# Tanh written back into PSUM, and modulation and scan on VectorE done from there

## The chip, the cores and the metric

One core of a Trainium2 chip. The metric is device microseconds for one execution. The inputs are a batch of 8 rows of 256 tokens with 128 channels, all in fp32.

## The reference

Four blocks follow each other, each added to x. The first one is where the change lies. Cut to what matters:

```python
ctx   = causal_ema(x, tau_ctx)                              # h[t] = a*h[t-1] + x[t]
wg    = sigmoid(concat([x, ctx]) @ Wg.T + bg)
gated = x * wg
h1    = gelu(x @ Wn1.T + bn1)
mod   = 0.5 + sigmoid(h1 @ Wn2.T + bn2)                     # 8 numbers a token
traces = vmap(lambda tau, m: causal_ema(gated * m, tau))    # 8 scans
temporal = sum_d traces[d] * softmax(blend)[d]
gate  = sigmoid(temporal @ Wtemp.T + btemp)
soma  = gelu(x @ Wsoma.T + bsoma)
x = x + layernorm(soma * gate @ Wout.T) * gamma + beta
x = x + w0 * expert_ffn(x) + w1 * shared_ffn(x)             # 512 wide, an expert by label
x = x + lora(x) + emb                                       # by language
x = x + masked_softmax(tanh(x @ W1 + b1) @ v) @ x / count   # attention pooling
```

## The kernel before

The work is a pipeline of five steps over the 8 batch rows, written by hand for every engine. In stage s, each engine runs one body that interleaves the steps of five batch rows: **head** (row s: ctx, gate, h1, the eight modulated scans), **tail** (row s-1: temporal gate, Wout, layer norm, transposed x1), **ffn** (row s-2: eight up chunks of a gated network, four shared and four of the expert, with their down products), **attn** (row s-3: mixing the two networks, the language product, scores) and **pool** (row s-4: softmax, pooling, store). Stages 0 to 3 and 8 to 11 are unrolled, stages 4 to 7 are a loop on the engines (`pipeline`, lines 67 to 86). The order of instructions on each engine is the order of the code; engines meet only by semaphores, and each engine works in order.

The eight scans of a head go in four rounds r of two. A round is: TensorE writes 128x512 products into a PSUM bank (`mods` of TensorE, line 587, called mods(r) below), ScalarE takes the tanh of the bank into the SBUF tile `tmod` (line 436), VectorE computes `gm` = (tmod + 2) * gated from two SBUF tiles (`modulate`, line 774) and scans along time over two SBUF tiles, alpha_t and gm, into `trace` (`scan`, line 784). GpSimd multiplies the traces of rounds 0 and 1 by blend weights and adds them (lines 335 to 363); TensorE takes those of rounds 2 and 3 itself (line 623).

The bank of a round is given by `mod_ps`:

```python
def mod_ps(n, r):
    return (pPool if early(n) and r % 2 else pHead)[:, :].rearrange("p (d t) -> p d t", d=2)
```

`early(n)` holds for heads 0 to 3, which alternate pHead and pPool. In heads 4 to 7, the loop's, pPool is used by the pool step, and all four rounds use pHead. pHead also takes the h1 and soma products (lines 599 and 600) at the start of a stage and the gate's product wg (lines 637 and 638). As written before, TensorE may write the next round into a bank once the tanh has read it (semaphore mod_act), and h1 of the next head once all four tanh are done.

Around this: an up chunk k (up(k), lines 559 to 561) is six matmuls into one of three banks pL; ScalarE takes a gelu of one half of it and VectorE the product with the other half (hid(k), line 766), which frees the bank; down(k) (line 574) multiplies hid(k) into pAcc. The first up chunk of a row also waits for x1lo, which GpSimd computes at the end of its stage (line 368). `gated` (line 829), the normed tile (line 860), the x1 sum (line 867), the tanh of the attention (line 491) and its product tv (line 851) are small operations of VectorE and ScalarE with both inputs in SBUF or with results in SBUF. At the start of a stage TensorE issues h1, soma, up(0) to up(2), then the transposes into pPool (line 612), the temporal gate (lines 620 and 623) and the rest.

Of the kernel before, what the change touches and what calls it, by code (L numbers as in the profile page):

```python
# [5 lines left out]
P = 128  # L6
B, T, E = 8, 256, 128
# [81 lines left out]
def build(nc, xT_d, x_d, l0_d, vec_d, swi_d, swog_d, exp_d, lora_d, emb_d, label_d, out_d):  # L89
    with ExitStack() as ctx:  # L90
# [50 lines left out]
        twg = sb("twg", [P, T])  # L141
        gated = sb("gated", [P, T])
        tmod = sb("tmod", [P, D, T])
        gm = sb("gm", [P, D, T])
# [9 lines left out]
        normed = sb("normed", [P, TC, E])  # L154
# [22 lines left out]
        th = sb("th", [P, TC, A])  # L177
# [21 lines left out]
        s_ps = pAtt[:, 0:T]  # L199
        exT_ps = pPool[:, :].rearrange("p (c t) -> p c t", c=TC)  # L200
# [182 lines left out]
        def _(act):  # L383
# [50 lines left out]
            def mods(n, r):  # L434
                act.wait_ge(mod_mm, n * RND + r + 1)
                act.activation(tmod[:, 2 * r:2 * r + 2], mod_ps(n, r), ACT.Tanh, scale=0.5).then_inc(mod_act, 1)  # L436
# [7 lines left out]
            def body(head, tail, ffn, attn, pool):  # L444
# [69 lines left out]
        def _(pe):  # L514
# [61 lines left out]
            def mods(n, r):  # L576

                if r == 0:
# [130 lines left out]
        def _(dve):  # L709
# [58 lines left out]
            def modulate(n, r):  # L768

                two = slice(2 * r, 2 * r + 2)  # L770
# [3 lines left out]
                dve.scalar_tensor_tensor(out=gm[:, two], in0=tmod[:, two], scalar=2.0,  # L774
                                         in1=gated[:].unsqueeze(1).to_broadcast([P, 2, T]), op0=ALU.add, op1=ALU.mult).then_inc(gm_done, 1)

            def scan(n, r):
# [6 lines left out]
                dve.tensor_tensor_scan(trace[:, two].rearrange(flat), alpha_t[:, two].rearrange(flat), gm[:, two].rearrange(flat),  # L784
# [7 lines left out]
            def body(head, tail, ffn, attn, pool):  # L792
# [42 lines left out]
                if head is not None:  # L835
                    modulate(head, 0)
                if ffn is not None:
# [4 lines left out]
                if head is not None:  # L842
                    scan(head, 0)
                if attn is not None:
                    dve.wait_ge(xz_mm, attn + 1)
                    dve.tensor_tensor(at_batch(x3z, attn), xz_ps, lang[:, XZ:LANG].unsqueeze(1).to_broadcast([P, TC, XZ]), ALU.add).then_inc(x3z_done, 1)
                if head is not None:
                    modulate(head, 1)
                if attn is not None:
                    dve.wait_ge(th_done, attn + 1)  # L850
                    dve.tensor_tensor(tv[:], th[:], vec[:, V_V:V_V + A].unsqueeze(1).to_broadcast([P, TC, A]), ALU.mult).then_inc(tv_done, 1)  # L851
                if ffn is not None:
                    hidden(ffn, 4)
# [3 lines left out]
                if tail is not None:  # L857
                    dve.wait_ge(rstd_done, tail + 1)
                    for c in range(TC):
                        dve.scalar_tensor_tensor(out=normed[:, c], in0=out_ps[:, c], scalar=rstd[:, c:c + 1], in1=vec[:, V_GAMMA:V_GAMMA + E],  # L860
                                                 op0=ALU.mult, op1=ALU.mult).then_inc(norm_done, 1)
                if head is not None:
                    scan(head, 1)
                if tail is not None:
                    dve.wait_ge(norm_done, (tail + 1) * TC)
                    dve.wait_ge(xb_done, tail + 1)
                    dve.tensor_tensor(x1[:], normed[:], xb[:], ALU.add).then_inc(x1_done, 1)
                if ffn is not None:
                    hidden(ffn, 5)
                    hidden(ffn, 6)  # L870
# [5 lines left out]
                if ffn is not None:  # L876
                    hidden(ffn, 7)
                if attn is not None:
                    mask_scores(attn, 1)
                if head is not None:  # L880
                    modulate(head, 2)
                    modulate(head, 3)
                    scan(head, 2)
                    scan(head, 3)
                if pool is not None:
# [64 lines left out]
```

## Time and profile before

| what | us |
|---|---|
| median of 3 runs (208.64 to 211.16) | 208.97 |
| the profiled execution | 211.08 |
| its span, from first to last instruction | 209.3 |
| busy in the span: TensorE | 171.0 |
| busy: VectorE | 162.4 |
| busy: GpSimd | 132.6 |
| busy: ScalarE | 118.7 |

In the profile PE is TensorE's matmuls and PEld its weight loads, DVE is VectorE, ACT ScalarE, POOL GpSimd; DVEq is VectorE's own queue. A row of a timeline has the start, the duration, the engine, the line of the kernel, the operation, what it writes and reads, and in brackets how long the engine had been idle and what ended that. Rows of one engine may overlap a little, as the next instruction starts before the last results of the one ahead are written; the time an operation costs its engine is therefore the distance between starts. The chain of waits follows the work that ended last back through what released it.

### The profile page before, as it was taken

What the parts mean: (1) busy time and instruction counts of PE and PEld (TensorE: products, weight loads), DVE (VectorE), ACT (ScalarE), POOL (GpSimd) and SP (SyncE); (2) the same over time, 40 slices, a digit from 0 to 9 for tenths busy, and PEclk for the clock granted to TensorE, in tenths of its full rate; (3) what the DMA queues carried; (4) which work ended last, traced back from release to release, by engine and by line L of the source; (5) the groups of instructions that cost most, each with busy time, mean ns of one, the idle gap of its engine ahead of it and who ended that gap; (6) DMA issues with size and microseconds to landing.
All of it is one profiled execution on the core that took longest, in us unless ns stands there. A gap on an engine that the chain in (4) does not pass through costs nothing.

```text
span 209.3 us, 3602 instructions
## 1 busy us (share of the span) xinstructions
PE 171.0 (82%) x1024; PEld 150.6 (72%) x1024; DVE 162.4 (78%) x348; ACT 118.7 (57%) x299; POOL 132.6 (63%) x133
## 2 busy tenths in 40 slices
PE   5379993799579969997799779977897679999653
PEld 5257882699559958796589668966896569999433
DVE  1929969926994999899969996999699947557341
ACT  4523442608473759585948594859485726684330
POOL 8946939954995697489737974797479905141000
PEclk9999998569999999999999999999999999999955
DMA  7990000000330033004300420043004210430200
GB/s 177 360 327 36 0 3 0 0 0 3 132 105 0 0 132 105 0 0 132 102 25 0 132 100 25 0 132 100 25 0 132 100 28 5 178 78 31 75 25 25
DMA packets 8893, 14.81 MB, mean 71 GB/s; under 512 B 802, under 2 KB 4770, under 8 KB 8882
## 3 DMA queue, kind: packets, MB, share of 16 engines
q1 hardware_dynamic: 8706, 14.48, 21.5%
q10 hardware_dynamic: 176, 0.20, 0.3%
q8 instruction: 5, 0.08, 0.2%
q14 instruction: 6, 0.05, 0.1%
HBM read 10.21 MB, written 1.05 MB: 54 GB/s over the span
## 4 chain that ended last, share of the span: by engine, by line
PE 37%; DVE 33%; issue 13%; POOL 9%; ACT 4%; DVEq 2%; DMA 2%; POOLq 0%
DVE gm L774 8%; PE pTail L623 7%; DVE trace L784 5%; DVE hid L766 4%; PE pL L559 3%; PE pL L561 3%; POOL mix L338 3%; PE pL L560 3%; PE pPool L612 2%; PE pL L531 2%; POOL mix L335 2%; PE pHead L637 2%; PE pAcc L574 2%; DVE tv L851 2%; PE pPool L675 2%
## 5 line engine op out<-in xcount | busy, mean ns | idle before, releaser
L326 POOL TENSOR_TENSOR ewi_lo<-ew,ewi_hi 128x256 fp32r<-128x256 f32 x32 | 28.1, 879 | 36.3 <-ACT ewi_hi L432 35.4
L784 DVE TENSOR_TENSOR_SCAN trace<-alpha_t,gm 128x512 f32<-128x512 f32 x32 | 46.6, 1476 | 0.1
L425 ACT ACTIVATE gact<-pL 128x256 f32<-128x256 f32 x64 | 22.9, 385 | 16.3 <-PE pL L561 16.3
L774 DVE SCALAR_TENSOR_TENSOR gm<-tmod,gated 128x512 f32<-128x512 f32 x32 | 29.6, 942 | 2.9 <-ACT tmod L436 2.9
L766 DVE TENSOR_TENSOR hid<-gact,pL 128x256 f32<-128x256 f32 x64 | 25.5, 411 | 1.1 <-ACT gact L425 1.1
L559 PE MATMUL pL<-x1hi,swi_hi 128*128 128x256 f32 (+1 forms) x64 | 20.6, 321 | 5.1 <-POOL x1lo L368 5.1
L335 POOL TENSOR_TENSOR mix<-trace,blend 128x512 f32<-128x512 f32 x16 | 18.6, 1166 | 4.2 <-DVE trace L784 4.2
L338 POOL TENSOR_TENSOR mix<-mix 128x256 f32<-128x256 f32 x16 | 19.7, 1233 | 1.3
L559 PE MATMUL pL<-x1hi,ewi_hi 128*128 128x256 f32 (+1 forms) x64 | 19.3, 301 | 0.9 <-POOL ewi_lo L326 0.9
L560 PE MATMUL pL<-x1lo,swi_hi 128*128 128x256 f32 (+1 forms) x64 | 18.8, 293 | 0.0
L561 PE MATMUL pL<-x1hi,swi_lo 128*128 128x256 f32 (+1 forms) x64 | 18.8, 293 | 0.0
L457 ACT ACTIVATE tgate<-pTail,halfb 128x256 f32<-128x256 f32 x8 | 3.8, 474 | 26.1 <-PE pTail L623 26.1
L559 PEld LDWEIGHTS pL<-x1hi,swi_hi 128*128 128x128 f32 x64 | 12.9, 201 | 7.9 <-POOL x1lo L368 4.7
L561 PE MATMUL pL<-x1hi,ewi_lo 128*128 128x256 f32 (+1 forms) x64 | 18.0, 282 | 0.0
L560 PE MATMUL pL<-x1lo,ewi_hi 128*128 128x256 f32 (+1 forms) x64 | 18.0, 281 | 0.0
L436 ACT ACTIVATE tmod<-pHead 128x512 f32<-128x512 f32 x24 | 14.4, 600 | 6.0 <-PE pHead L587 6.0
L574 PE MATMUL pAcc<-hid,swog 128*128 128x256 f32 x64 | 17.6, 379 | 0.0
L623 PE MATMUL pTail<-trace,wtd 128*128 128x256 f32 x64 | 15.2, 381 | 0.5 <-DVE trace L784 0.5
L574 PE MATMUL pAcc<-hid,ewo 128*128 128x256 f32 x64 | 15.1, 379 | 0.0
L356 POOL TENSOR_TENSOR rstd<-vare,mhalf 128x2 f32<-128x2 f32 x8 | 11.5, 1441 | 4.2 <-DVE vare L841 3.5
L623 PEld LDWEIGHTS pTail<-trace,wtd 128*128 128x128 f32 x64 | 12.2, 192 | 2.6 <-DVE trace L784 0.9
L432 ACT ACTIVATE ewi_hi<-ew 128x256 fp32r<-128x256 f32 x32 | 13.4, 418 | 0.0
(136 smaller groups left out, 477.2 us busy)
## 6 DMA issues: line engine op xcount, KB each, us to landing
ew<-in_experts SPq DMA_DIRECT2D x8, 512.0 KB, 3.6
mask<-masktab SPq DMA_DIRECT2D x8, 257.0 KB, 2.3
ewo<-in_experts SPq DMA_DIRECT2D x8, 256.0 KB, 2.7
lang<-langtab SPq DMA_DIRECT2D x8, 160.0 KB, 2.9
out<-res SPq DMA_DIRECT2D x8, 128.0 KB, 1.8
xT<-in_xT SPq DMA_DIRECT2D x1, 896.0 KB, 7.5
swi<-in_swi SPq DMA_DIRECT2D x1, 512.0 KB, 6.1
swog<-in_swog SPq DMA_DIRECT2D x1, 384.0 KB, 5.4
```

The lines of the kernel that those rows point to most:

```text
L326: pool.tensor_tensor(lo, w, hi.bitcast(F32), ALU.subtract).then_inc(ew_lo, 1)
L335: pool.tensor_tensor(mix[:, 2 * r:2 * r + 2], trace[:, 2 * r:2 * r + 2], blend[:, 2 * r:2 * r + 2].unsqueeze(2).to_broadcast([P, 2, T]), A ...
L338: pool.tensor_tensor(mix[:, 2 * r], mix[:, 2 * r], mix[:, 2 * r + 1], ALU.add).then_inc(mix_done, 1)
L425: act.activation(gact[:, k % NB], pL[k % NB][:, 0], ACT.Gelu_apprx_tanh).then_inc(gelu_done, 1)
L559: pe.matmul(o, whi[:, a, f], x1hi[:, tokens(n)], start=True, stop=False)
L560: pe.matmul(o, whi[:, a, f], x1lo[:, tokens(n)], start=False, stop=False)
L561: mm = pe.matmul(o, wlo[:, a, f], x1hi[:, tokens(n)], start=False, stop=True)
L574: pe.matmul(pAcc[:, k // FC], wo[:, k % FC], hid[:, k], start=k % FC == 0, stop=k % FC == FC - 1).then_inc(down_mm, 1)
L623: mm = pe.matmul(gate_ps, wtd[:, i], trace[:, 4 + i], start=False, stop=i == 3)
L766: dve.tensor_tensor(hid[:, k], gact[:, k % NB], pL[k % NB][:, 1], ALU.mult).then_inc(hid_done, 1)
L774: dve.scalar_tensor_tensor(out=gm[:, two], in0=tmod[:, two], scalar=2.0, in1=gated[:].unsqueeze(1).to_broadcast([P, 2, T]), op0=ALU.add, o ...
L784: dve.tensor_tensor_scan(trace[:, two].rearrange(flat), alpha_t[:, two].rearrange(flat), gm[:, two].rearrange(flat), 0.0, ALU.mult, ALU.ad ...
```

## The change

The tanh of a round is written back into the bank that it was read from; modulate works in that bank, in place; the scan reads it there. The SBUF tiles tmod and gm go. The gate's tanh goes back into pHead as well, and the normed tile and the attention's tanh into PSUM. TensorE's waits move accordingly: a bank is free only when the scan has read it. The order of TensorE, ScalarE and GpSimd is unchanged; VectorE's body is reordered so that each modulation is followed at once by its scan.

```diff
         x3z = sb("x3z", [P, B, TC, XZ])
-        th = sb("th", [P, TC, A])
...
+        th_ps = pAtt[:, 448:448 + TC * A].rearrange("p (c a) -> p c a", c=TC)
...
             def mods(n, r):
                 act.wait_ge(mod_mm, n * RND + r + 1)
-                act.activation(tmod[:, 2 * r:2 * r + 2], mod_ps(n, r), ACT.Tanh, scale=0.5).then_inc(mod_act, 1)
+                act.activation(mod_ps(n, r), mod_ps(n, r), ACT.Tanh, scale=0.5).then_inc(mod_act, 1)
...
-                    act.activation(twg[:], wg_ps, ACT.Tanh, bias=halfb[:, 0:1], scale=0.5).then_inc(wg_act, 1)
+                    act.activation(wg_ps, wg_ps, ACT.Tanh, bias=halfb[:, 0:1], scale=0.5).then_inc(wg_act, 1)
...
-                    act.activation(th[:], at_batch(x3z, attn)[:, :, E:XZ], ACT.Tanh).then_inc(th_done, 1)
+                    act.activation(th_ps, at_batch(x3z, attn)[:, :, E:XZ], ACT.Tanh).then_inc(th_done, 1)
...
                     pe.wait_ge(h1_split, n + 1)
...
-                    pe.wait_ge(wg_act, n + 1)
+                    pe.wait_ge(gated_done, n + 1)
                 elif r > 1 or not early(n):
-                    pe.wait_ge(mod_act, n * RND + r - int(early(n)))
+                    pe.wait_ge(scan_done, n * RND + r - int(early(n)))
...
                     if not first(head):
-                        pe.wait_ge(mod_act, head * RND)
+                        pe.wait_ge(scan_done, head * RND)
                     pe.matmul(h1_ps, l0w[:, L0_N1:L0_N1 + 96], xT[:, tokens(head)], start=True, stop=True)
...
-                dve.scalar_tensor_tensor(out=gm[:, two], in0=tmod[:, two], scalar=2.0,
+                dve.scalar_tensor_tensor(out=mod_ps(n, r), in0=mod_ps(n, r), scalar=2.0,
                                          in1=gated[:].unsqueeze(1).to_broadcast([P, 2, T]), op0=ALU.add, op1=ALU.mult).then_inc(gm_done, 1)
...
-                dve.tensor_tensor_scan(trace[:, two].rearrange(flat), alpha_t[:, two].rearrange(flat), gm[:, two].rearrange(flat),
+                dve.tensor_tensor_scan(trace[:, two].rearrange(flat), alpha_t[:, two].rearrange(flat), mod_ps(n, r).rearrange(flat),
...
-                    dve.scalar_tensor_tensor(out=gated[:], in0=twg[:], scalar=1.0, in1=xT[:, tokens(head)],
+                    dve.scalar_tensor_tensor(out=gated[:], in0=wg_ps, scalar=1.0, in1=xT[:, tokens(head)],
...
-                    dve.tensor_tensor(tv[:], th[:], vec[:, V_V:V_V + A].unsqueeze(1).to_broadcast([P, TC, A]), ALU.mult).then_inc(tv_done, 1)
+                    dve.tensor_tensor(tv[:], th_ps, vec[:, V_V:V_V + A].unsqueeze(1).to_broadcast([P, TC, A]), ALU.mult).then_inc(tv_done, 1)
...
-                        dve.scalar_tensor_tensor(out=normed[:, c], in0=out_ps[:, c], scalar=rstd[:, c:c + 1], in1=vec[:, V_GAMMA:V_GAMMA + E],
+                        dve.scalar_tensor_tensor(out=out_ps[:, c], in0=out_ps[:, c], scalar=rstd[:, c:c + 1], in1=vec[:, V_GAMMA:V_GAMMA + E],
...
-                    dve.tensor_tensor(x1[:], normed[:], xb[:], ALU.add).then_inc(x1_done, 1)
+                    dve.tensor_tensor(x1[:], out_ps, xb[:], ALU.add).then_inc(x1_done, 1)
```

VectorE's body from the x2 product on, before: modulate(0), hid(3), vare, scan(0), x3z, modulate(1), tv, hid(4), score, normed, scan(1), x1, hid(5), hid(6), count, mask(0), hid(7), mask(1), modulate(2), modulate(3), scan(2), scan(3), pooled result. After: modulate(0), scan(0), hid(3), vare, x3z, hid(4), modulate(1), scan(1), tv, normed, score, x1, modulate(2), scan(2), hid(5), count, mask(0), hid(6), mask(1), modulate(3), scan(3), hid(7), pooled result.

On VectorE, the end of the loop's body, before (nsm is a mask, gm a modulation, trace a scan, res the pooled result; "waits" names the semaphores):

```order
L789 ISA nmax 128x1
L771 REGISTER_ALU
L774 SCALAR_TENSOR_TENSOR gm<-tmod,gated 128x512 [waits mod_act]
L771 REGISTER_ALU
L774 SCALAR_TENSOR_TENSOR gm<-tmod,gated 128x512 [waits mod_act]
L784 SCALAR_TENSOR_TENSOR trace<-alpha_t,gm 128x512 [waits gate_mm,gm_done]
L784 SCALAR_TENSOR_TENSOR trace<-alpha_t,gm 128x512 [waits gm_done]
L890 ISA [waits rden_done,pool_mm]
```

and after, where the tile of modulation and scan is pHead:

```order
L784 ISA nmax 128x1
L766 REGISTER_ALU
L769 SCALAR_TENSOR_TENSOR pHead<-pHead,gated 128x512 [waits mod_act]
L779 SCALAR_TENSOR_TENSOR trace<-alpha_t,pHead 128x512 [waits gm_done]
L761 REGISTER_ALU
L762 TENSOR_TENSOR hid<-gact,pL 128x256 [waits gelu_done]
L885 ISA [waits rden_done,pool_mm]
```

One pair of modulation and scan has gone forward, and the product hid(7) now stands between scan(3) and the pooled result.

On TensorE, the start of the loop's body, from the branch to the first up chunk, before and after in one piece of each (pHead<-xT,l0w is h1 and soma, pL<-x1hi the up chunk):

```order
L599 ISA [waits mod_act]
L599 MATMUL pHead<-xT,l0w 96x256
L600 MATMUL pHead<-xT,l0w 128x256
L546 REGISTER_ALU
L554 ISA [waits x1_lo]
L559 ISA [waits hid_done]
```

```order
L595 ISA [waits scan_done]
L595 MATMUL pHead<-xT,l0w 96x256
L596 MATMUL pHead<-xT,l0w 128x256
L542 REGISTER_ALU
L550 ISA [waits x1_lo]
L555 ISA [waits hid_done]
```

The order is the same; the semaphore in front of h1 is the scan's.

On TensorE, the second round mods(1) in the loop's body with what stands behind it (pAtt<-lang,x2T is the language product xz, pAcc<-hid a down product), before and after:

```order
L587 MATMUL pHead<-h1s,n2w 128x256 [waits mod_act]
L587 MATMUL pHead<-h1s,n2w 128x256
L660 REGISTER_ALU [waits x2_done]
L662 MATMUL pAtt<-lang,x2T 128x160 [waits ld_lang]
L662 MATMUL pAtt<-lang,x2T 128x160
L574 MATMUL pAcc<-hid,swog 128x256 [waits x2_done,hid_done]
```

```order
L583 MATMUL pHead<-h1s,n2w 128x256 [waits scan_done]
L583 MATMUL pHead<-h1s,n2w 128x256
L656 REGISTER_ALU [waits x2_done]
L658 MATMUL pAtt<-lang,x2T 128x160 [waits ld_lang]
L658 MATMUL pAtt<-lang,x2T 128x160
L570 MATMUL pAcc<-hid,swog 128x256 [waits x2_done,hid_done]
```

Here too only the semaphore differs: the products behind it are those of other batch rows.

## Rows read from the trace of the kernel before

**Rows 1.** Windows: stretch, length, busy PE, PEld, DVE, ACT, POOL, clock, DMA share, GB/s.

```profile
104.91:125.98 21.07, 18.32 (x120) 16.41 (x121) 19.08 (x43) 14.60 (x37) 15.43 (x14) 1.00 0.19 64
```

**Rows 2.** Chain of waits at the loop stage's end: start, us, engine, line.

```profile
118.68 0.41 DVE hid L766
...
120.36 2.27 DVE gm L774 x2
...
123.17 0.04 DVEq L83
...
124.00 0.24 issue
...
124.24 1.19 DVE trace L784
```

**Rows 3.** Timeline, TensorE, same stage: start, us, operation, idle before.

```profile
110.17 0.48 PE L587 MATMUL pHead<-h1s,n2w 98*128 98x256 f32 x2
...
112.15 0.71 PE L662 MATMUL pAtt<-lang,x2T 128*128 128x160 f32 x4
...
120.92 0.59 PE L599 MATMUL pHead<-xT,l0w 128*96 x2
...
122.32 0.38 PE L559 MATMUL pL<-x1hi,swi_hi 128*128 x1 [0.38 <-POOL x1lo L368]
...
124.43 0.28 PE L561 MATMUL pL<-x1hi,swi_lo 128*128 x1
```

**Rows 4.** All instructions of a line: ns shortest/median/longest, first and last start.

```profile
L774 DVE SCALAR_TENSOR_TENSOR gm<-tmod,gated x32: 660/692/1522, 15.2 to 163.6; 128x512 f32<-128x512 f32 x32
...
L784 DVE TENSOR_TENSOR_SCAN trace<-alpha_t,gm x32: 1190/1376/1944, 15.9 to 166.4; 128x512 f32<-128x512 f32 x32
...
L766 DVE TENSOR_TENSOR hid<-gact,pL x64: 405/409/424, 42.8 to 192.3; 128x256 f32<-128x256 f32 x64
```

**Rows 5.** Timeline, VectorE, same loop stage.

```profile
110.25 0.88 DVE L829 SCALAR_TENSOR_TENSOR gated<-twg,xT 128x256 f32<-128x256 f32 x1
...
111.44 0.68 DVE L774 SCALAR_TENSOR_TENSOR gm<-tmod,gated 128x512 f32<-128x512 f32 x1
...
112.65 1.21 DVE L784 TENSOR_TENSOR_SCAN trace<-alpha_t,gm 128x512 f32<-128x512 f32 x1
```

**Rows 6.** Timeline, VectorE, stage 8, where GpSimd is idle.

```profile
177.26 0.60 DVE L860 SCALAR_TENSOR_TENSOR normed<-pTail,rstd,vec 128x128 f32<-128x128 f32 x2
...
177.89 0.42 DVE L867 TENSOR_TENSOR x<-normed,xb 128x256 f32<-128x256 f32 x1
```

**Rows 7.** Timeline, VectorE and then TensorE, stages 0 and 1.

```profile
15.18 0.69 DVE L774 SCALAR_TENSOR_TENSOR gm<-tmod,gated 128x512 f32<-128x512 f32 x1 [1.12 <-ACT tmod L436]
...
15.90 1.22 DVE L784 TENSOR_TENSOR_SCAN trace<-alpha_t,gm 128x512 f32<-128x512 f32 x1
...
31.23 1.22 DVE L784 TENSOR_TENSOR_SCAN trace<-alpha_t,gm 128x512 f32<-128x512 f32 x1
...
21.80 1.06 PE L599 MATMUL pHead<-xT,l0w 128*96 128x256 f32 x2
...
35.90 0.69 PE L692 MATMUL pTail<-ident,x 128*128 128x128 f32 x2 [3.50 <-DVE x L867]
...
36.38 1.06 PE L599 MATMUL pHead<-xT,l0w 128*96 128x256 f32 x2
...
40.66 0.58 PE L559 MATMUL pL<-x1hi,swi_hi 128*128 128x256 f32 x1 [1.09 <-POOL x1lo L368]
```

**Rows 8.** Timeline, ScalarE, the loop stage.

```profile
109.25 0.47 ACT L466 ACTIVATE twg<-pHead,halfb 128x256 f32<-128x256 f32 x1
...
110.69 0.60 ACT L436 ACTIVATE tmod<-pHead 128x512 f32<-128x512 f32 x1 [0.30 <-PE pHead L587]
```

**Rows 9.** Windows of stages 1 and 2, columns as in rows 1.

```profile
34.00:36.00 2.00, 0.10 (x1) 0.10 (x2) 2.00 (x3) 0.00 (x0) 1.96 (x2) 0.79 0.00 0
...
44.00:46.00 2.00, 2.00 (x10) 1.82 (x9) 0.00 (x0) 0.00 (x0) 0.82 (x2) 0.65 0.00 0
```

More of the change, by code:

```diff
@@ L153, in build @@
         rstd = sb("rstd", [P, TC])
-        normed = sb("normed", [P, TC, E])
         xb = sb("xb", [P, TC, E])
@@ L768, in modulate @@
             def modulate(n, r):
-                two = slice(2 * r, 2 * r + 2)
                 dve.wait_ge(mod_act, n * RND + r + 1)
@@ L836, in body @@
                     modulate(head, 0)
+                    scan(head, 0)
                 if ffn is not None:
@@ L841, in body @@
                     dve.tensor_scalar(vare[:], var[:], LN_EPS, None, ALU.add).then_inc(vare_done, 1)
-                if head is not None:
-                    scan(head, 0)
                 if attn is not None:
@@ L846, in body @@
                     dve.tensor_tensor(at_batch(x3z, attn), xz_ps, lang[:, XZ:LANG].unsqueeze(1).to_broadcast([P, TC, XZ]), ALU.add).then_inc(x3z_done, 1)
+                if ffn is not None:
+                    hidden(ffn, 4)
                 if head is not None:
                     modulate(head, 1)
+                    scan(head, 1)
                 if attn is not None:
                     dve.wait_ge(th_done, attn + 1)
-                    dve.tensor_tensor(tv[:], th[:], vec[:, V_V:V_V + A].unsqueeze(1).to_broadcast([P, TC, A]), ALU.mult).then_inc(tv_done, 1)
-                if ffn is not None:
-                    hidden(ffn, 4)
+                    dve.tensor_tensor(tv[:], th_ps, vec[:, V_V:V_V + A].unsqueeze(1).to_broadcast([P, TC, A]), ALU.mult).then_inc(tv_done, 1)
+                if tail is not None:
+                    dve.wait_ge(rstd_done, tail + 1)
+                    for c in range(TC):
+                        dve.scalar_tensor_tensor(out=out_ps[:, c], in0=out_ps[:, c], scalar=rstd[:, c:c + 1], in1=vec[:, V_GAMMA:V_GAMMA + E],
+                                                 op0=ALU.mult, op1=ALU.mult).then_inc(norm_done, 1)
                 if attn is not None:
@@ L857, in body @@
                 if tail is not None:
-                    dve.wait_ge(rstd_done, tail + 1)
-                    for c in range(TC):
-                        dve.scalar_tensor_tensor(out=normed[:, c], in0=out_ps[:, c], scalar=rstd[:, c:c + 1], in1=vec[:, V_GAMMA:V_GAMMA + E],
[L861 to L864, printed above, removed]
                     dve.wait_ge(norm_done, (tail + 1) * TC)
                     dve.wait_ge(xb_done, tail + 1)
-                    dve.tensor_tensor(x1[:], normed[:], xb[:], ALU.add).then_inc(x1_done, 1)
+                    dve.tensor_tensor(x1[:], out_ps, xb[:], ALU.add).then_inc(x1_done, 1)
+                if head is not None:
+                    modulate(head, 2)
+                    scan(head, 2)
                 if ffn is not None:
                     hidden(ffn, 5)
-                    hidden(ffn, 6)
                 if attn is not None:
@@ L876, in body @@
                 if ffn is not None:
-                    hidden(ffn, 7)
+                    hidden(ffn, 6)
                 if attn is not None:
@@ L880, in body @@
                 if head is not None:
-                    modulate(head, 2)
                     modulate(head, 3)
-                    scan(head, 2)
                     scan(head, 3)
+                if ffn is not None:
+                    hidden(ffn, 7)
                 if pool is not None:
```

3 lines of the change are left out of this document (removed).

## Prediction

> **What bounds the kernel now.** I read the windows by stage first. A loop stage, counted from the transposes into pPool at 104.91 to the next at 125.98, takes 21.07 us, with VectorE busy for 19.08 and TensorE for 18.32 [rows 1]: two engines that are both nearly full. Then the chain of waits, to see which of them ends last. At a stage's end it runs on VectorE: the last two modulations from 120.36, then two scans, the second at 124.24 for 1.19, so until 125.43 [rows 2]; two small products (0.51) and the transposes at 125.98 follow. TensorE waits there for VectorE. It had already used that time, though: the h1 and soma products of the next batch row ran from 120.92 and the first three up chunks from 122.32 to 124.7 [rows 3], while scans 2 and 3 were still going. That overlap is what the change touches.
>
> Next, the shortest, median and longest of one operation. Modulations take 660, 692 and 1522 ns and scans 1190, 1376 and 1944, while the 64 hid products, which have one operand in PSUM, take 405 to 424 [rows 4]. So operations with two SBUF inputs are stretched at times, and those with one operand in PSUM are not.
>
> **What it takes away.** Modulate, scan, gated, tv and the x1 sum each lose one SBUF input. In a loop stage the last two modulations take 2.27 together, against a clean row of 0.68, and the scan that starts after them at 122.63 takes 1.61, against 1.21 [rows 2, 5]; gated's row is 0.88 against 0.42 for a clean product of its size [rows 5, 6]. With the x1 sum, tv and the handovers I put this at 3.0 us of VectorE time a stage, an estimate from these rows, and count it as gone.
>
> **What it adds.** The tile that the scan reads is now the matmul's own bank. So mods(r) waits for scan(r-1) rather than for tanh(r-1), in heads 4 to 7, where all four rounds use pHead; heads 0 to 3 alternate two banks and wait for scan(r-2). mods(0) waits for gated. And h1 of the next head waits for all four scans. Behind each of these stand, in TensorE's order, the up and down products of another batch row. VectorE's own order also puts the product hid(7) behind scan(3); down(7) waits for it, and h1 stands behind down(7).
>
> I worked one loop stage, on the clock of before from 104.91. Costs: a modulation 0.69, or 0.72 from its start to that of the scan that needs it (15.18 to 15.90 [rows 7]); a scan 1.2; two normed and the wait behind them 0.63, x1 0.42 [rows 6]; hid, count, mask, hid, mask 1.5 (118.68 to 120.36, less 0.2 for a clean count [rows 2]); from a matmul round's start to its tanh 0.52 (110.17 to 110.69), a tanh 0.60 [rows 3, 8]; 0.03 or 0.04 for each handover.
> - Up to xsh nothing changes. gated starts at 110.25 as before [rows 5], but ends at 110.67, clean. mods(0) waits for it: 110.71 instead of 110.17. tanh from 111.24 to 111.84; modulation 111.87; scan(0) 112.6 to 113.8. Before, it started at 112.65 [rows 5]: no loss yet, since two small operations that stood in front of it now stand behind.
> - mods(1) 113.84, then the xz product (0.71 [rows 3]), x3z, hid(4); modulation 115.53, scan(1) 116.25 to 117.45.
> - mods(2) 117.5, tanh to 118.6. Meanwhile VectorE does tv, normed, score and x1 (1.15). Modulation 118.63, scan(2) to 120.55.
> - mods(3) at 120.7, behind up(6), the pooled product, up(7) and down(2); tanh to 121.85. VectorE does hid(5), the count, both masks and hid(6) until 122.05; modulation, then scan(3) to 123.97.
> - hid(7) to 124.35, down(7) to 124.62, h1 and soma (2 x 0.43) to 125.48, three up chunks (122.32 to 124.43, the start of the last of 18 products [rows 3]; 2.15) to 127.63, transposes.
>
> That is 22.72 against 21.07, so **+1.65 a stage**. Scan(3) ends 1.4 us earlier than at 125.43, but 3.7 us of work that TensorE mostly did beside the scans now lies behind them. Without the 3.0 us taken from VectorE the stage would be up to 4.6 longer.
>
> Terms over the program:
> - Stages 3 to 6: 4 x 1.65 = 6.6.
> - Stage 2 has no x3z, masks or count in its tail, 1.2 less: 0.45.
> - Stage 7 is followed by no h1 (0.86 less): 0.8.
> - Stages 0 and 1. In stage 0 scan(0) ends at 15.18 + 0.36 (gated in front) + 1.94 = 17.48, and three rounds of 1.9 follow, to 23.2. h1, which ran from 21.80 [rows 7], comes 1.1 to 1.4 later. In stage 1 gated costs 0.36 more, so scan(0), which ended at 32.45, ends at 33.9 [rows 7]; three more rounds of 1.9 with vare, normed and x1 between them (1.2) end at 40.8. h1, soma and the warm-up products follow, 3.0 as they ran from 36.38, at the low clock; so up(0) starts at 43.8 instead of 40.66 [rows 7]. That is +3.1 if the clock returns at the same distance behind up(0), and about +1.75 if it returns as soon after 40.8 as it did after 40.66, in the slice from 44 to 46 [rows 9]. I take 2.4.
> - The turn of the loop. VectorE's queue spends 0.83 (123.17 to 124.00 [rows 2]) on branches and what else it has to do there. TensorE's turn lies behind a backlog of down products; in the changed kernel it starts only when hid(7) lets down(7) go. No row shows its price: between 0 and 0.83, I take 0.4, at three turns 1.2.
>
> Sum: 6.6 + 0.45 + 0.8 + 2.4 + 1.2 = **+11.45 us**. The profiled execution took 211.08 (span 209.3 and 1.8 around it), so the same execution would take 222.5. The median of the runs shown is 208.97, 2.1 below it; carried over to that, 220.4.
>
> **Costs that no row shows.** No row of before has VectorE or ScalarE writing into PSUM, or a scan reading it. Bounds for a tanh: 0.47 (the row of half its width) to 1.2 (twice its own row, if reading and writing one bank take turns [rows 8]). For a modulation: 0.60 to 1.52, its longest. For a scan: 1.13 to 1.94, its longest. I take 0.60, 0.69 and 1.2, because the hid rows at 405 to 424 [rows 4] with a PSUM operand are no longer than a clean SBUF sum of the same size (0.42 [rows 6]). Each 0.1 on one of these is 0.4 a stage, 3.2 in all. The attention's tanh and normed in PSUM lie beside this chain; I cost them at nothing, and at 0.1 to 0.2 a stage if the writes are dear.
>
> The hid rows show no price for a PSUM operand. The Trainium skill, in VectorE: DVE Perf Modes, under The TRN2 errata, gives VectorE a fixed 120 cycles on an operation from PSUM against 58 from SBUF. By that, as an estimate from the page, eight chained operations a stage are 0.5 us longer and the time is about 224. The trace does not agree, by the 405 to 424 above.
>
> **Rivals.**
> - In-place steps dearer: read and write of one bank get in each other's way. Tanh and modulation 0.15 longer each is 1.2 a stage over seven stages: 229. Nothing in the rows speaks for it, and nothing excludes it.
> - The clock falls. It did while TensorE stood idle for 3.50 us before 35.90 [rows 7]: mean 0.79 in the slice from 34 [rows 9], and 0.5 behind it. The new stalls are about 2.2 us, twice a stage. At half the clock h1, soma and three up chunks, 3.0 us, take 3.0 more; at four boundaries: 232.
> - In-place steps cheaper: tanh at 0.47 and modulation at 0.60, 0.9 a stage over seven stages, and TensorE's loop turn free: 220.4 - 6.3 - 1.2 = 213, at the edge of no change.
> - VectorE's freed 3.0 us decides: faster. If TensorE's new waits fall where it has nothing else to do, the four loop stages each shrink by 3.0: 197. The 19.08 of 21.07 busy [rows 1] speaks for it. The schedule above speaks against it: four rounds of 3.1 to 3.7 us through one bank, then 3.7 us of TensorE work, leave no room. The Trainium skill (SBUF — State Buffer, Who interferes with whom) says that a VectorE instruction with at most one SBUF input does not contend with GpSimd. By that the 3.0 us are really freed, as the even hid rows show, and this rival has its supply.
>
> **How the numbers follow.** Forecast 0.60 (214 to 226, from +-0.7 us a stage); dearer steps 0.14; falling clock 0.07; cheaper steps 0.12; VectorE decides 0.07. About 2% is what a measurement of this kernel tells from no change, so from 204.8 to 213.2 counts as the same: most of the cheaper case and a little of the forecast's lower edge, 0.14. Faster 0.07, slower 0.79. The range 211 to 229 leaves out the faster case, the falling clock and the far end of dearer steps.
>
> **What would show it.** Right: modulations near 0.69 and scans near 1.2 throughout, with no long ones; loop stages near 22.7; TensorE's idle time before mods and before h1 put down to the scan, and before down(7) to hid(7). Wrong: h1 starting with no wait; loop stages under 21; modulations or tanh rows over 0.8; a granted clock under 0.95 inside the loop.

## The result, and the profile after

The changed kernel takes 223.86 us in the median of ten runs (223.03 to 226.34), the kernel before, measured beside it, 211.07 (208.03 to 212.15, ten runs): a ratio of 1.071, 95% interval 1.064 to 1.078. It is slower. The profiled execution took 225.05 with a span of 223.2; that of before took 211.08 with a span of 209.3, so the shift to be explained is 13.97 us, where the sum had 11.45.

First, what the operations themselves cost now. One line's instructions, ns shortest/median/longest, first and last start; these answer to [rows 4, 8]:

```profile
L769 DVE SCALAR_TENSOR_TENSOR pHead<-pHead,gated x24: 689/699/700, 15.0 to 178.5; 128x512 f32<-128x512 f32 x24
L779 DVE TENSOR_TENSOR_SCAN trace<-alpha_t,pHead x24: 1219/1220/1221, 15.8 to 179.2; 128x512 f32<-128x512 f32 x24
L432 ACT ACTIVATE pHead<-pHead x24: 553/582/582, 14.4 to 177.8; 128x512 f32<-128x512 f32 x24
L762 DVE TENSOR_TENSOR hid<-gact,pL x64: 394/410/423, 45.8 to 207.0; 128x256 f32<-128x256 f32 x64
L824 DVE SCALAR_TENSOR_TENSOR gated<-pHead,xT x8: 411/414/425, 13.1 to 166.4; 128x256 f32<-128x256 f32 x8
```

The stretching is gone: the scan's longest is 1221 where it was 1944, the modulation's 700 where it was 1522. The eight of each in pPool read much the same (tanh 582 to 607). So the relief was real, and reading and writing one bank cost nothing that shows. Yet the stages are longer. Windows from transposes to transposes (stretch, length, busy PE, PEld, DVE, ACT, POOL, clock, DMA share, GB/s), to be held against [rows 1]:

```profile
88.25:113.07 24.82, 20.18 (x122) 17.99 (x121) 16.13 (x41) 14.27 (x37) 10.17 (x15) 0.93 0.18 54
113.07:136.36 23.29, 18.56 (x123) 16.33 (x122) 15.91 (x41) 14.74 (x37) 10.72 (x15) 1.00 0.18 58
136.36:161.14 24.78, 20.11 (x122) 17.93 (x121) 16.10 (x41) 14.70 (x37) 10.60 (x15) 0.93 0.17 54
161.14:183.44 22.30, 17.57 (x119) 15.68 (x117) 15.28 (x40) 13.70 (x35) 10.66 (x14) 1.00 0.15 49
```

In the second of them VectorE is busy for 15.91 in place of 19.08, GpSimd for 10.72 in place of 15.43, and yet the stage is longer. Counted the same way, the four stages before took 21.77, 21.07, 21.07 and 21.65, so these are 3.1, 2.2, 3.7 and 0.7 longer. Who waits is in the view of waits (us in total, times, longest):

```profile
PEld pHead L583 <- DVE trace L779: 17.7, 10, 2.4
PEld pAcc L570 <- DVE hid L762: 11.4, 8, 2.2
...
PE pHead L583 <- DVE trace L779: 14.6, 9, 2.0
PE pAcc L570 <- DVE hid L762: 8.3, 7, 1.8
PE pHead L595 <- DVE trace L779: 3.6, 2, 2.7
PE pHead L583 <- DVE gated L824: 3.3, 7, 1.1
```

All four waits are ones that the change made: mods for a scan, down(7) for hid(7), h1 for the last scan, mods(0) for gated. The wait of h1 for the scan shows twice only, ahead of the loop; in the loop h1 comes right behind down(7). VectorE's timeline in the stage from 113.07, where the clock is 1.00 (answers to [rows 5]):

```profile
118.35 0.41 DVE L824 SCALAR_TENSOR_TENSOR gated<-pHead,xT 128x256 f32<-128x256 f32 x1
...
120.03 0.70 DVE L769 SCALAR_TENSOR_TENSOR pHead<-pHead,gated 128x512 f32<-128x512 f32 x1 [0.88 <-ACT pHead L432]
120.77 1.22 DVE L779 TENSOR_TENSOR_SCAN trace<-alpha_t,pHead 128x512 f32<-128x512 f32 x1
...
123.25 0.49 DVE L840 TENSOR_TENSOR x3z<-pAtt,lang 128x320 f32 x1 [0.87 <-PE pAtt L658]
...
123.98 0.69 DVE L769 SCALAR_TENSOR_TENSOR pHead<-pHead,gated 128x512 f32<-128x512 f32 x1
...
127.13 0.70 DVE L769 SCALAR_TENSOR_TENSOR pHead<-pHead,gated 128x512 f32<-128x512 f32 x1
...
130.40 0.69 DVE L769 SCALAR_TENSOR_TENSOR pHead<-pHead,gated 128x512 f32<-128x512 f32 x1
131.13 1.22 DVE L779 TENSOR_TENSOR_SCAN trace<-alpha_t,pHead 128x512 f32<-128x512 f32 x1
132.27 0.40 DVE L762 TENSOR_TENSOR hid<-gact,pL 128x256 f32<-128x256 f32 x1
```

From one modulation to the next are 3.95, 3.15 and 3.27 us. The chain matmul, tanh, modulation, scan through one bank takes 3.1 of each and sets the pace. In the first, 0.8 more goes to x3z, which VectorE computes from the language product that TensorE issues behind mods(1), and to hid(4). VectorE's spare time falls inside this chain. Behind the last scan hid(7) goes first, and TensorE's timeline shows what waited for it, in the same stage; the two rows before it are the stalls in front of mods(1) and mods(2):

```profile
122.04 0.51 PE L583 MATMUL pHead<-h1s,n2w 98*128 98x256 f32 x2 [1.23 <-DVE trace L779]
125.98 0.50 PE L583 MATMUL pHead<-h1s,n2w 98*128 98x256 f32 x2 [2.03 <-DVE trace L779]
...
127.03 1.05 PE L671 MATMUL pPool<-x3z,exT 128*128 x8
...
132.72 0.70 PE L570 MATMUL pAcc<-hid,ewo 128*128 128x256 f32 x2 [1.08 <-DVE hid L762]
```

And the same place one stage earlier, with the windows there:

```profile
97.22 0.50 PE L583 MATMUL pHead<-h1s,n2w 98*128 98x256 f32 x2 [1.19 <-DVE trace L779]
101.17 0.51 PE L583 MATMUL pHead<-h1s,n2w 98*128 98x256 f32 x2 [2.03 <-DVE trace L779]
...
102.76 1.91 PE L671 MATMUL pPool<-x3z,exT 128*128 x8
```
```profile
101.00:102.00 1.00, 0.83 (x5) 0.84 (x6) 1.00 (x6) 0.28 (x1) 1.00 (x2) 0.76 0.78 250
102.00:105.00 3.00, 3.00 (x16) 3.00 (x16) 2.45 (x4) 0.97 (x3) 1.74 (x3) 0.51 0.32 124
105.00:106.00 1.00, 1.00 (x10) 0.97 (x8) 0.79 (x5) 0.17 (x1) 0.00 (x0) 1.00 0.00 0
```

The stalls have the same length in both stages, 1.2 and 2.03 us. In one of them the granted clock falls to half (1.2 in place of 2.4 GHz) for some 3 us after the second stall, and the eight products of L671 take 1.91 in place of 1.05; in the next it stays up. That is what makes the stages of 24.8 out of 23.3; the run with work in the stall, below, tests it.

Ahead of the loop the same waits show. In stage 1 h1 comes behind the fourth scan, and the clock, down already, is back later than in [rows 9]. TensorE's timeline and the windows:

```profile
40.78 1.17 PE L595 MATMUL pHead<-xT,l0w 128*96 128x256 f32 x2 [2.71 <-DVE trace L779]
```
```profile
44.00:46.00 2.00, 2.00 (x11) 2.00 (x10) 0.19 (x1) 1.35 (x2) 1.56 (x3) 0.50 0.00 0
46.00:48.00 2.00, 2.00 (x12) 1.93 (x12) 0.23 (x1) 0.00 (x0) 0.00 (x0) 0.77 0.00 0
```

h1 of batch row 2 starts at 40.78 where the working had the fourth scan's end at 40.8.

### The profile page after: what moved, and what is told of

Its sections match the earlier page's. It is cut to its first block, busy times and chain, and to the rows that moved or that the text cites. A ratio compares the mean times of both kernels' runs of the same rounds, so it can differ in the third digit from the quotient of the medians.

```text
span 223.2 us, 3602 instructions
## 1 busy us (share of the span) xinstructions
PE 175.9 (79%) x1024; PEld 153.5 (69%) x1024; DVE 135.5 (61%) x348; ACT 119.1 (53%) x299; POOL 96.1 (43%) x133
## 3 DMA queue, kind: packets, MB, share of 16 engines
HBM read 10.21 MB, written 1.05 MB: 50 GB/s over the span
## 4 chain that ended last, share of the span: by engine, by line
PE 51%; DVE 32%; issue 7%; ACT 6%; DMA 2%; DVEq 1%
DVE trace L779 11%; PE pTail L619 6%; DVE pHead L769 6%; PE pL L555 5%; PE pL L556 5%; PE pL L557 5%; PE pAcc L570 4%; PE pHead L583 4%; PE pPool L671 4%; DVE hid L762 4%; ACT pHead L432 3%; DVE pPool L769 2%; PE pHead L595 2%; PE pHead L633 2%; PE pAtt L658 2%
## 5 line engine op out<-in xcount | busy, mean ns | idle before, releaser
L322 POOL TENSOR_TENSOR ewi_lo<-ew,ewi_hi 128x256 fp32r<-128x256 f32 x32 | 23.4, 731 | 46.8 <-ACT ewi_hi L428 45.9
L779 DVE TENSOR_TENSOR_SCAN trace<-alpha_t,pHead 128x512 f32<-128x512 f32 x24 | 29.3, 1220 | 0.8
L432 ACT ACTIVATE pHead<-pHead 128x512 f32<-128x512 f32 x24 | 13.9, 581 | 26.5 <-PE pHead L583 26.5
L583 PE MATMUL pHead<-h1s,n2w 98*128 98x256 f32 x48 | 13.3, 362 | 18.1 <-DVE trace L779 14.6
L583 PEld LDWEIGHTS pHead<-h1s,n2w 98*128 98x128 f32 x48 | 8.3, 208 | 23.4 <-DVE trace L779 17.7
L570 PE MATMUL pAcc<-hid,ewo 128*128 128x256 f32 x64 | 17.2, 392 | 8.3 <-DVE hid L762 8.3
L769 DVE SCALAR_TENSOR_TENSOR pHead<-pHead,gated 128x512 f32<-128x512 f32 x24 | 16.7, 697 | 10.7 <-ACT pHead L432 10.3
L570 PEld LDWEIGHTS pAcc<-hid,ewo 128*128 128x128 f32 x64 | 11.5, 189 | 12.7 <-DVE hid L762 11.4
L331 POOL TENSOR_TENSOR mix<-trace,blend 128x512 f32<-128x512 f32 x16 | 16.7, 1042 | 3.8 <-DVE trace L779 3.8
L340 POOL TENSOR_TENSOR h1s<-h1f,zeros 96x256 fp32r<-96x256 f32 x8 | 6.9, 869 | 20.6 <-ACT h1f L445 20.6
L453 ACT ACTIVATE tgate<-pTail,halfb 128x256 f32<-128x256 f32 x8 | 3.8, 474 | 19.4 <-PE pTail L619 19.4
```

The costliest lines, as they stand in the source:

```text
L322: pool.tensor_tensor(lo, w, hi.bitcast(F32), ALU.subtract).then_inc(ew_lo, 1)
L432: act.activation(mod_ps(n, r), mod_ps(n, r), ACT.Tanh, scale=0.5).then_inc(mod_act, 1)
L570: pe.matmul(pAcc[:, k // FC], wo[:, k % FC], hid[:, k], start=k % FC == 0, stop=k % FC == FC - 1).then_inc(down_mm, 1)
L583: mm = pe.matmul(mod_ps(n, r)[:, i], n2w[0:98, d:d + 1].to_broadcast([98, P]), h1s[0:98], start=True, stop=True)
L769: dve.scalar_tensor_tensor(out=mod_ps(n, r), in0=mod_ps(n, r), scalar=2.0, in1=gated[:].unsqueeze(1).to_broadcast([P, 2, T]), op0=ALU.add, ...
```

## The experiments

Each ratio is against runs of the kernel before made beside it (medians 210.60, 209.96 and 209.39). Loop stages are counted from transposes to transposes. The name in brackets is the one by which the expectations call a run.

**VectorE's new order alone** (e1_order). The change's tiles go back to SBUF and TensorE's waits back to those of before; only VectorE's order is new.

```diff
-                    pe.wait_ge(gated_done, n + 1)
+                    pe.wait_ge(wg_act, n + 1)
...
-                    pe.wait_ge(scan_done, n * RND + r - int(early(n)))
+                    pe.wait_ge(mod_act, n * RND + r - int(early(n)))
...
-                act.activation(mod_ps(n, r), mod_ps(n, r), ACT.Tanh, scale=0.5)
+                act.activation(tmod[:, 2 * r:2 * r + 2], mod_ps(n, r), ACT.Tanh, scale=0.5)
```

> VectorE's new order alone: the tiles stay in SBUF and TensorE's waits stay those of before. If the order by itself closes the boundary between stages (hid(7) behind scan(3), down(7) behind hid(7), h1 behind down(7)), h1 and three up chunks move behind the scans as they do in the changed kernel, with the scans still stretched: 3.1 us a loop stage, a ratio to before of 1.07 to 1.10. If only the new waits on the scan cost, the ratio is 0.99 to 1.02.

Measured: 238.20, 238.82, 242.49 and 243.19 us (no interval was formed) against 210.60, so 1.13 to 1.15, more than either expectation had. The first three loop stages take 25.11, 25.26 and 26.52, VectorE busy for 19.4 to 19.8 of them, with a granted clock of 0.93, 0.93 and 0.87. TensorE's waits in the stage from 119.24:

```profile
133.06 0.69 PE L683 MATMUL pAtt<-ident,score 128*128 128x128 f32 x2 [2.75 <-DVE score L861]
140.87 0.70 PE L575 MATMUL pAcc<-hid,ewo 128*128 128x256 f32 x2 [2.42 <-DVE hid L767]
```

The order by itself, with data in SBUF, costs more than the whole change does: score stands behind scan(1), hid(7) behind scan(3), and the scans are still stretched.

**Order and waits, data through SBUF** (e2_waits_sbuf). As above with the new waits kept; it differs from the changed kernel in the place of the tiles alone.

> The changed order and the changed waits, but tanh, modulation and scan go through SBUF tiles as before, so that nothing is taken off VectorE. If the 3.0 us a stage of stretched operations are on the chain, loop stages come near 26 us and the ratio to before is 1.12 to 1.17. If the chain is one of handovers that the stretching does not touch, the ratio stays at the changed kernel's 1.06 to 1.08.

Measured: 251.65 us (251.16 to 253.06), 1.199 (1.190 to 1.208), above the 1.12 to 1.17 expected. Its scans, and two stages at full clock:

```profile
L784 DVE TENSOR_TENSOR_SCAN trace<-alpha_t,gm x32: 1224/1632/1945, 16.3 to 207.2; 128x512 f32<-128x512 f32 x32
```
```profile
130.59:157.57 26.98, 18.81 (x123) 16.27 (x121) 19.72 (x41) 15.21 (x37) 13.91 (x15) 1.00 0.15 50
157.57:184.54 26.97, 18.79 (x122) 16.26 (x121) 19.72 (x41) 14.71 (x37) 13.42 (x15) 1.00 0.16 50
```

With order and waits equal, PSUM is worth 26.98 - 23.29 = 3.7 us a stage and some 27 us in all. So the change does bring what it has to give, and loses more than that to its order and waits. With data in SBUF the order alone stands at 238 to 243 us, and the waits bring it to 251.65; no run parts the two with the scan's data in PSUM.

**hid(7) in front of modulation 3** (e3_hid7), in the changed kernel:

```diff
+                if ffn is not None:
+                    hidden(ffn, 7)
                 if head is not None:
                     modulate(head, 3)
                     scan(head, 3)
-                if ffn is not None:
-                    hidden(ffn, 7)
```

> The changed kernel with one line moved: hid(7) in front of modulate(3). If hid(7) and down(7) stand on the chain at the boundary, each stage from 2 to 7 gets 0.4 to 0.9 us back, the ratio to before is 1.04 to 1.055, and TensorE waits for the scan itself before h1. If h1's own wait for the scan is all there is, 1.06 to 1.08 as in the changed kernel.

Measured: 225.17 us (223.82 to 225.68), 1.072 (1.062 to 1.082): nothing gained in total. Its first three loop stages are alike now, 24.02, 24.03 and 24.03, and all four have the clock down (0.92 to 0.93):

```profile
87.13:111.15 24.02, 20.02 (x123) 18.05 (x121) 16.07 (x41) 13.38 (x36) 9.41 (x14) 0.93 0.18 56
111.15:135.18 24.03, 20.01 (x122) 18.05 (x121) 16.04 (x41) 14.80 (x37) 10.65 (x15) 0.93 0.17 56
```

Whether hid(7) gained something that the clock took back is open with this run alone.

**Work in the stall** (e4_fill). The changed kernel, and eight products of the identity into a free part of pPool before mods(2), so that TensorE has something to do in the 2.03 us stall:

```diff
                 if head is not None:
+                    if pool is not None:
+                        pe.wait_ge(exT_copy, pool + 1)
+                        for _ in range(8):
+                            pe.matmul(pPool[:, 3 * P:4 * P], ident[:], ident[:], start=True, stop=True)
                     mods(head, 2)
```

> The changed kernel with eight products of the identity (1.7 us) in TensorE's idle time in front of mods(2), in the loop's four stages, into a part of pPool that nobody reads. If the falling clock is what made the loop stages of 24.8 us longer than the one of 23.3, all are near 23.2, the granted clock is 1.00 in each, and the time is 2.5 to 3.5 us under the changed kernel's (ratio 1.05 to 1.06). If the clock only goes along with the wait, the time is that of the changed kernel or longer.

Measured: 222.90 us (222.51 to 223.36), 1.062 (1.053 to 1.070). The windows:

```profile
88.50:111.80 23.30, 20.41 (x138) 18.32 (x137) 15.94 (x41) 14.22 (x37) 10.23 (x15) 1.00 0.18 59
111.80:135.08 23.28, 20.33 (x138) 18.27 (x137) 15.92 (x41) 14.65 (x37) 10.65 (x15) 1.00 0.17 58
```

The clock stays at 1.00 and the long stages are gone: 24.82 to 23.30, and 24.78 to 23.46. The stages give 2.8 us; the span moved by 1.8 (223.2 to 221.4), as the first of these stages began 0.29 later and what stands behind the last one took 0.75 longer, and the ratio by some 0.01. The ratio's interval overlaps that of the changed kernel; it is the stages that show the effect.

**Both edits together** (e7_hid7_fill), hid(7) in front and the eight products.

> The changed kernel with both edits at once: hid(7) in front of modulation 3, and the eight identity products before mods(2). Theory (hid(7) behind the last scan costs 0.8 to 1.1 us a stage, which in e3_hid7 was given back to the falling clock): clock 1.00 in the four loop stages, stages of 22.2 to 22.8, 217 to 220 us, ratio 1.035 to 1.048. Rival (hid(7) is not a cost at all, since h1 behind it waits for the last scan anyway): stages of 23.2 to 23.5 as in e4_fill, ratio 1.055 to 1.07.

Measured: 218.70 us (218.39 to 219.31), 1.044 (1.035 to 1.053). Loop stages 22.83 and 22.82 at a clock of 1.00: against the last run hid(7) was worth 0.47 in each of the first two stages, less than the 0.8 to 1.1 expected, and 1.28 in the fourth (22.31 to 21.03). Over the kernel the ratio went from 1.062 to 1.044, inside the theory's range and outside the rival's. Without the products the clock had taken that back (stages of 24.03). That the middle stages gain no more has the rival's reason: TensorE still waits for scans, before mods(1) and before h1:

```profile
118.35 0.50 PE L583 MATMUL pHead<-h1s,n2w 98*128 98x256 f32 x2 [1.24 <-DVE trace L783]
...
129.13 0.67 PE L595 MATMUL pHead<-xT,l0w 128*96 x2 [0.75 <-DVE trace L783]
```

**hid(7) in front, order alone** (e1b_order_hid7). The first experiment with the same move.

> As e1_order (VectorE's new order alone, all tiles in SBUF, TensorE's waits those of before), with hid(7) in front of modulation 3. Theory (what the new order costs is mostly down(7), h1 and the next up chunks standing behind hid(7) and so behind the last scan): the wait of 2.4 us before down(7) goes, loop stages fall from 25.1 to 26.5 to about 23, 229 to 234 us, ratio 1.085 to 1.11. Rival (the cost is the score behind scan 1, which holds up(7) and all behind it by 2.75 us): 237 us or more, ratio over 1.12.

Measured: 220.93 us (218.81 to 225.14), 1.054 (1.042 to 1.066), under the 1.085 to 1.11 of its theory. The first three loop stages take 22.8 us. One place in the order was worth some 17 to 22 us here, where h1 waits for no scan. The three stages are equally long, 22.83, 22.81 and 22.80, though the granted clock is 1.00 in the first and 0.93 in the two others: TensorE is busy for 1.0 us more there (19.86 against 18.82), and that falls into its idle time, so the fallen clock costs nothing in this run. TensorE still waits 2.75 us for score in front of its transposes.

**Only the small tiles in PSUM** (e5_small). Before, with twg, th and normed in PSUM; VectorE's order as before, mods(0) waits for gated.

```diff
-                    pe.wait_ge(wg_act, n + 1)
+                    pe.wait_ge(gated_done, n + 1)
...
-                    dve.scalar_tensor_tensor(out=gated[:], in0=twg[:], scalar=1.0, in1=xT[:, tokens(head)],
+                    dve.scalar_tensor_tensor(out=gated[:], in0=wg_ps, scalar=1.0, in1=xT[:, tokens(head)],
```

> The kernel before with only the small tiles in PSUM: the gate's tanh, the attention's tanh and normed are written into PSUM; the modulator's tanh, modulation and scan go through SBUF as before, VectorE's order is that of before, and mods(0) waits for gated. Theory (the changed kernel's relief is real and was lost to waits, so a relief without new long waits shows): gated falls from 0.88 to about 0.42, tv from 0.75 to under 0.3, the x1 sum from 0.88 to 0.42, 1.3 to 1.4 us a stage, and the four loop stages shrink by 1.0 to 1.4 each from 21.07: 203 to 207 us, ratio 0.965 to 0.985. Rival (TensorE at 18.3 of 21.07 us is the second bound, and what VectorE gains it waits for): loop stages over 20.8, ratio 0.99 to 1.0.

Measured: 216.48 us (214.32 to 216.84), 1.029 (1.018 to 1.040): slower, which neither theory had. Its loop stage of 21.78 at full clock, VectorE's timeline and the window:

```profile
134.49 0.41 DVE L827 SCALAR_TENSOR_TENSOR gated<-pHead,xT 128x256 f32<-128x256 f32 x1
...
136.19 0.69 DVE L772 SCALAR_TENSOR_TENSOR gm<-tmod,gated 128x512 f32<-128x512 f32 x1 [0.90 <-ACT tmod L434]
...
140.64 1.64 DVE L782 TENSOR_TENSOR_SCAN trace<-alpha_t,gm 128x512 f32<-128x512 f32 x1
...
147.01 3.37 DVE L782 TENSOR_TENSOR_SCAN trace<-alpha_t,gm 128x512 f32<-128x512 f32 x2
```
```profile
129.15:150.93 21.78, 18.47 (x120) 16.35 (x120) 18.90 (x43) 14.60 (x36) 14.90 (x14) 1.00 0.20 62
```

gated fell to 0.41 as expected, and tv and the x1 sum with it. But VectorE's busy time in the stage is 18.90 against 19.08 [rows 1]: the scan in the middle now takes 1.64 and the last two 3.37. What three operations no longer take, others take in addition. On top comes a new idle time of 0.90 before modulation 0, since mods(0) now waits for gated. The four loop stages make 2.25 of the 5.7 us by which its span is longer than before; 1.85 lie ahead of them, and 1.7 in the stage behind them, where the granted clock is 0.90 in place of 1.00.

**The scan's input in SBUF, all else in PSUM** (e6_gm_sbuf). As the last, and the tanh in place in PSUM; the modulation reads it there and writes gm to SBUF. TensorE's bank is free at the modulation. VectorE's order is that of before, with modulation 2 moved up. (The waits of the change would not allow that order in heads 4 to 7: modulation 3 stands in front of scan(2), and mods(3) would wait for scan(2).)

```diff
-                    pe.wait_ge(mod_act, n * RND + r - int(early(n)))
+                    pe.wait_ge(gm_done, n * RND + r - int(early(n)))
...
+                if head is not None:
+                    modulate(head, 2)
                 if ffn is not None:
                     hidden(ffn, 5)
...
-                    modulate(head, 2)
                     modulate(head, 3)
```

> As e5_small, and the modulator's tanh in place in PSUM too; the modulation reads it there and writes gm to SBUF, so the scan reads SBUF as before and TensorE's bank is free at the modulation, not at the scan. VectorE's order is that of before, with modulation 2 moved up in front of hid(5). Theory (most of the change's relief can be had without the bank waiting for a scan): the pair of modulations at a stage's end falls from 2.27 to 0.69 each, which with the small tiles is 2 to 2.5 us a stage: loop stages of 18.7 to 19.3, 196 to 201 us, ratio 0.93 to 0.955. Rival (the bank's new wait for the modulation costs as much as it frees, or TensorE is the bound): no faster than e5_small within 1%. Second rival (short TensorE stalls before mods let the clock fall): loop stages with a granted clock under 0.97 and a ratio over 0.97.

Measured: 204.68 us (203.21 to 205.85), 0.977 (0.966 to 0.988): faster than before, though by less than expected. Loop stages of 19.63, at full clock:

```profile
122.08:141.71 19.63, 18.36 (x121) 16.47 (x121) 16.77 (x43) 14.60 (x38) 13.40 (x14) 1.00 0.22 69
```
```profile
137.21 0.68 DVE L771 SCALAR_TENSOR_TENSOR gm<-pHead,gated 128x512 f32<-128x512 f32 x1
137.81 3.34 DVE L781 TENSOR_TENSOR_SCAN trace<-alpha_t,gm 128x512 f32<-128x512 f32 x2
```

The pair of modulations that took 2.27 [rows 2] is two of 0.67 and 0.68. The last two scans, still with two SBUF inputs, take 3.34.

**Modulation 2 moved up, nothing else** (e10_mod2_up), in the kernel before, to part the last run's order from its memory (the two lines on modulation 2 in the diff above).

> The kernel before with nothing but modulation 2 moved up in front of hid(5): the part of e6_gm_sbuf's edit that is order and not memory. Theory (e6's gain is the relief of SBUF inputs): the two modulations no longer stand side by side, but each still reads two SBUF inputs; loop stages of 20.6 to 21.2, ratio 0.985 to 1.005. Rival (the gain is the place of the modulation): loop stages under 20.2 and a ratio under 0.98.

Measured: 209.40 us (208.78 to 210.42), 1.000 (0.996 to 1.004), the first three loop stages of 20.87 to 20.94. The place of the modulation is worth nothing that shows; the gain of the run above does not lie in that order but in its tiles.

**Two more steps on e6_gm_sbuf.** First the two res operations in front of modulation 3 and the last scans, so that the transposes are not behind scan 3 (e8_res_early); then also gated in front of hid(2) (e9_gated_early).

```diff
                     mask_scores(attn, 1)
+                if pool is not None:
...
+                        dve.scalar_tensor_tensor(out=at_batch(res, pool)[:, c], in0=pool_ps[:, c], scalar=rden[:, c:c + 1], in1=at_batch(x3z, pool)[:, c, 0:E],
+                                                 op0=ALU.mult, op1=ALU.add).then_inc(res_done, 1)
                 if head is not None:
                     modulate(head, 3)
                     scan(head, 2)
                     scan(head, 3)
```
```diff
+                if head is not None:
+                    dve.wait_ge(wg_act, head + 1)
+                    dve.scalar_tensor_tensor(out=gated[:], in0=wg_ps, scalar=1.0, in1=xT[:, tokens(head)],
+                                             op0=ALU.add, op1=ALU.mult).then_inc(gated_done, 1)
                 if ffn is not None:
                     hidden(ffn, 2)
```

> e6_gm_sbuf with the two res operations moved in front of modulation 3 and the last two scans, so that the transposes into pPool no longer stand behind scan 3. Theory (VectorE's end of a stage is on the path: scan 3, res 0.5, transposes 0.5, then the gate's products, and VectorE idle for 1.84 before grelu): TensorE starts the gate's products right at scan 3, 0.8 to 1.0 us earlier; loop stages of 18.6 to 18.9 against 19.63, ratio 0.95 to 0.968. Rival (TensorE, busy for 18.36 of 19.63, is the bound): stages over 19.3, ratio 0.97 or more.

> e8_res_early with gated moved up in front of hid(2), as mods(0) waits for it and VectorE then stands idle for 0.88 us before modulation 0. Theory (that wait is on the path): 0.4 to 0.7 us a stage less than e8_res_early, in all eight stages: ratio 0.01 to 0.025 lower. Rival (hid(2) and what hangs on it comes later by as much, or TensorE is full): within 0.005 of e8_res_early.

Measured, the first: 200.59, 203.53, 204.22 and 204.76 us (no interval was formed), loop stages of 19.47: only 0.16 less, so its theory fell. The transposes did go early, but VectorE's wait for grelu, the first step of the gate between the two networks, grew from 1.84 to 2.70 us. The second: 201.94 us (199.16 to 202.06), 0.960 (0.950 to 0.970), the fastest of all, with TensorE busy for nearly the whole stage:

```profile
103.34:122.31 18.97, 18.27 (x123) 16.36 (x121) 15.94 (x42) 14.59 (x37) 13.19 (x14) 1.00 0.20 71
```

That is 0.50 a stage for gated, as expected: of the two waits that the move into PSUM brings to this version, the one for gated could be moved out of the way.

## Why the prediction was right, and where it missed

- **Relief and in-place steps: held.** Modulation 0.70, scan 1.22, tanh 0.58 against 0.69, 1.2 and 0.60 taken. The rival of dearer steps is out, and so is the cheaper one. The trace agrees with the rule of the Trainium skill that the prediction named (SBUF — State Buffer, Who interferes with whom): scans with one SBUF input lie within 1219 to 1221, those of the same order and waits with two within 1224 to 1945. The Trainium skill's figures in VectorE: DVE Perf Modes (The TRN2 errata) gave, as an estimate, 0.06 us for each chained operation. The runs show less: 1.22 for a scan from PSUM against 1.19 for the shortest from SBUF [rows 4], and a modulation out of PSUM into SBUF (the faster version) took no less than 658 and no more than 692 ns, where the clean ones before were 660 to 692.
- **The loop stage: held, at full clock.** In the stage from 113.07 (8.16 behind the clock that the working used) modulation 0 started at 111.87, as worked out, the others at 115.82, 118.97 and 122.24 against 115.53, 118.63 and 122.05. The next transposes came at 128.20 against 127.63 + 0.4 for the loop's turn: 23.29 against 23.12. That the last figure is so close is luck. From down(7) to the transposes are 3.64 in the loop (132.72 to 136.36) and 3.52 in the unrolled stage ahead of it (84.73 to 88.25), so the turn shows as 0.12 and not 0.4. And the working gave down(7) 0.27 ahead of h1, where it took 0.53 to 0.57.
- **The terms of the sum.** Measured from one stage's first transpose or, ahead of the loop, temporal gate product (pTail<-mix: 44.67 and 47.36, 63.99 and 66.68, 83.57 and 88.69) to the next, before against after, in the span:

| term | taken, us | measured, us |
|---|---|---|
| stages 0 and 1 | 2.4 | 2.7 |
| stage 2 | 0.45 | 0.0 |
| stage 3 | 1.65 | 2.4 |
| stages 4 to 6, with the loop's turn | 6.15 | 9.0 |
| stage 7 | 0.8 | 0.65 |
| the stages behind the loop | 0 | -0.8 |
| sum | 11.45 | 13.9 |

The sum had no term for what comes behind the loop. There the kernel before ran a stretch of 7.8 us at a granted clock of 0.77, and the changed one ran the same stretch in 7.5 at 1.00.

- **The clock: the step that missed.** It stood among the rivals, at 0.07, and the forecast counted full clock in every stage. A granted clock under 0.95 inside the loop was one of its own signs of being wrong, and two loop stages show 0.93. The clock fell not at the stage's boundary, where the rival had it, but after the stalls before mods(1) and mods(2), and cost 1.5 each time, 3.0 together. The run with work in the stall takes nearly this away, 2.8 in the stages. It is more than the 2.5 us by which the sum of 11.45 was short of 13.97; the other terms were 0.5 too dear together. That the time still lay in a range which was to leave out the falling clock is luck in part: the fall came twice at 1.5, and not four times at 3.0. The error lay in making one mechanism the alternative to the other: the same stalls that made the forecast were followed by the lower clock.
- **"VectorE's freed time decides": its supply was there, its demand was not.** VectorE was idle for 7.4 of 23.29 us. Its busy time fell by 3.2 a stage, from 19.08 to 15.91, near the 3.0 taken. The prediction's account held here: the relief kept the stage from being longer still (26.98 with the tiles in SBUF), but what set its length was the chain through the bank. The kernel became faster than before only in the versions that don't hold the bank until the scan's end, 0.960 in the last.
- **hid(7) behind scan(3)** was named as a link of the chain, and TensorE does wait there for hid(7). Taking it out is worth only 0.47 in a middle stage, as h1 then waits for the same scan.

What lowers the clock in one stage and not in the next, after stalls of equal length, stays open.

## What to carry to other kernels

When a tile moves into the bank that a matmul writes, ask who is now the bank's last reader, and add up the chain through the bank (matmul, activation, each reader) for all the rounds of a stage. If that and what stands behind it come to more than the stage's length, they set the new length, and time freed on the reader's engine counts only as far as it shortens this chain. Let the first reader that has to write anyway write elsewhere, so that the bank is free one step earlier; here that, with VectorE's order left nearly as it was, gave 0.977 in place of 1.071. How much of that difference is the bank and how much the order, no run shows. And price a falling clock in the same sum as the stalls that a forecast makes, not as another outcome.

## What the runs showed of the hardware

- Relief in one VectorE operation came back as stretching in others: with the small tiles in PSUM, gated, tv and the x1 sum took 1.5 us less a stage, while scans and a small copy took 1.2 more, and VectorE's busy time fell by only 0.18. GpSimd still had nearly as much to do beside it (14.90 us against 15.43); that this is why is not shown by a run of its own. Where all the long operations had one SBUF input, both engines were relieved: GpSimd's 128x512 product of trace and blend took 1042 ns on the mean where it had taken 1166.
- A scan with one input in PSUM is constant to 2 ns over 32 instances (1219 to 1221), where one with both inputs in SBUF takes 1190 to 1944.
- The granted clock fell after stalls of 1.2 and 2.03 us in one stage and not after the same stalls in the next; with eight 128x128 products in the second stall it fell in no loop stage. With the new order alone and hid(7) in front, stages at 1.00 and at 0.93 were equally long (22.8 us).
